# Down projections in runs of four instead of pairs, with silu and h by halves and half of the expert results mixed from PSUM: a quantised convolution and a mixture of experts on eight cores

## The chip, the cores and the metric

The kernel runs on all eight cores of one Trainium2 chip; each core takes four of the 32 images. The metric is the time in microseconds (us) that the slowest core needs, as the device measures it; the value given is the median of three timed runs. Beside them one execution was recorded by the hardware profiler, and all rows below come from its slowest core.

A core has TensorE (PE, matrix products into PSUM; PEld is its loading of weights), VectorE (DVE), ScalarE (ACT), GpSimd (POOL) and SyncE (SP, which here only issues transfers). Each runs its own instructions in order, and they wait for one another through semaphores.

## The reference

```python
# x: (32, 64, 56, 56)
qw  = clip(round(w / mean|w|), -1, 1) * mean|w|
xs  = 127 / max|x| over (image, row, column)        # one per channel
qx  = clip(round(x * xs), -128, 127) / xs
y   = conv2d(qx, qw, 3x3, stride 1, padding 1) + bias
xn  = group_norm(y, 32 groups) * scale + shift
t   = tokens of xn                                  # 3136 per image, 64 channels
probs = softmax(t @ Wg)                             # 8 experts
gates = the two largest of probs, divided by their sum, else 0
for e in 8 experts:
    h  = silu(t @ w1[e] + b1[e]) * (t @ w3[e] + b3[e])   # 64 -> 128
    ye = h @ w2[e] + b2[e]                               # 128 -> 64
    routed += gates[:, e] * ye
shared = (silu(t @ sw1 + sb1) * (t @ sw3 + sb3)) @ sw2 + sb2
out = y + routed + shared                           # as an image again
```

Every expert is computed for every token; the gates do the choosing.

## The kernel before, in words

**First part (until about 110 us).** Each core reads all 32 images for the largest absolute value of each channel (SyncE's transfers into `amring`, VectorE's maxima), then quantises its own, and TensorE makes the convolution of images 0 and 1.

**Layout.** An image is held with its upper half in partitions 0 to 63 and its lower half in 64 to 127, 28 x 56 = 1568 positions each, cut into four tiles of 392 positions. `toka` and `tokb` hold the tokens of the two halves as a high part in partitions 0 to 63 and a low part (the rest after rounding) in 64 to 127, and `mw` holds the up weights, also high and low.

**Steps.** An image p has 36 steps k: 0 to 3 are the shared expert on the four tiles, then the eight experts of tile 0, of tile 1, and so on. In one step TensorE makes the gate values (`up_g`) and the up values (`up_u`), each for both halves and with both parts of the weights: eight products of 128 x 392 (line L1302) into two of three PSUM slots of two banks. ScalarE takes the silu of the gate slot (`silu`, L713, 128 x 784) and VectorE multiplies it with the up slot plus its bias to h (`hidden`, L1061, 128 x 784). The down projection (`down`, L1341) is two full-precision products, one for each half, side by side into one of two banks, `ye`. ScalarE evicts that with its bias to `ye_sb` (`expert_out`, L725), a ring of twelve. A shared result is added to the image on VectorE (`mix`, L1074). A routed one is multiplied by its row of gates, which a transfer has spread over the partitions (in `amring`): on VectorE (L1085) or, for half of the experts from image 1 on, on GpSimd (`gate`, L558); GpSimd adds the products to `acc` (`add`, L569), and SyncE stores a finished tile. Some rows of the trace name `mstage` for h, `ye_sb` or a product: a part of these rings lies in that buffer.

**Order.** The order on each engine is written out by hand: a function `body` of each engine goes through the steps, and constants say in which step a piece stands. `downs` says which down projections follow the ups of step k: in image 0 those of step k - 2 one by one until step 13, then, and in all other images, the two of steps k - 3 and k - 2 in every odd step. Those of the last two steps of image 3 stand behind its last step.

**The next image.** While image p goes through its steps, image p + 1 is prepared beside them: mean and variance (`group_mean`, `group_var`, two small products), normalised tokens in high and low (`apply`, `t_high`, `t_low`), eight routing products (`route`, L1236), the logits turned (`logits`, L1246), a chain of twelve VectorE operations that finds the two largest (`top2`, L976 to L1008), a tanh, seven operations for the gates, and the gates as rows (`gate_rows`, L1257). These rows are stored to `gates_d` and loaded from there, spread over the partitions, by SyncE (L450, L456). Image 0 does this for itself in its own steps 3 to 12. Behind the last step of images 0 and 1 stands the convolution of image p + 2 (L1167).

## Time and profile before

| | before |
|---|---|
| median of three timed runs | 494.91 us (494.27 to 495.02) |
| profiled execution | 491.2 us, its span 489.7 us |
| cores' spans | 486.3 to 489.7 us |
| TensorE busy | 391.2 us (80%), 2102 products |
| VectorE busy | 343.0 us (70%), 445 instructions |
| ScalarE busy | 260.3 us (53%), 364 instructions |
| GpSimd busy | 218.3 us (45%), 227 instructions |

The span is the time from the first to the last instruction of the slowest core; the profiled execution's own time is a little longer, since it also holds what lies around it. In the rows a start and a length are in microseconds from the span's start, L1302 is line 1302 of the kernel before, "out<-in" names what is written and read, "x8" counts instructions, and brackets hold idle time ahead of an instruction and what ended it. TensorE's products overlap: the length of one product is not the distance to the next. TensorE's granted clock is in the highest tenth in all of the 40 slices of the page.

### The profile page before, as it was taken

The page shows a single profiled execution, that of the slowest core. Times are in us where ns is not written, and L with a number is a line of the kernel's source. Part 1 is how long each engine was busy: PE and PEld are TensorE (multiplying, and loading weights), DVE is VectorE, ACT ScalarE, POOL GpSimd, SP SyncE. Part 2 cuts the span into 40 slices and gives each one's busy share as a digit, 9 for nine tenths or more (in the row PEclk, how much of TensorE's full clock was granted, in tenths as well). Part 3 has the DMA queues.
Part 4 walks back from the last instruction along what each step waited for, and adds up shares of the span by engine and source line. Part 5 has one row for each costly group of instructions (what it writes and reads, how often), then busy time and mean ns, then how long its engine had stood idle before and what let it go on. Part 6 is the DMA issues. An engine that isn't in the chain of part 4 may idle for free.

```text
span 489.7 us, 8256 instructions; the slowest of 8 cores (486.3 to 489.7 us)
## 1 busy us (share of the span) xinstructions
PE 391.2 (80%) x2102; PEld 290.1 (59%) x2102; DVE 343.0 (70%) x445; ACT 260.3 (53%) x364; POOL 218.3 (45%) x227
## 2 busy tenths in 40 slices
PE   0000004998997999999989999999899999999994
PEld 0000004996665766687657767867667767767762
DVE  1587677756778899828696994377969865565465
ACT  0010000557675766546767665468566666666663
POOL 6010600050000467826466667135656673466764
PEclk9999999999999999999999999999999999999999
DMA  7999999340006508506706360083061408406510
GB/s 213 300 326 323 333 336 316 120 125 2 0 1 155 118 22 210 133 25 150 197 1 150 82 133 19 9 216 64 2 150 49 101 25 194 88 17 133 131 35 17
DMA packets 12844, 61.46 MB, mean 126 GB/s; under 512 B 2816, under 2 KB 5504, under 8 KB 10624
## 3 DMA queue, kind: packets, MB, share of 16 engines
q1 hardware_dynamic: 10992, 59.01, 44.2%
q10 hardware_dynamic: 1808, 1.93, 1.4%
q8 instruction: 19, 0.31, 0.3%
q14 instruction: 25, 0.20, 0.2%
HBM read 54.91 MB, written 3.61 MB: 120 GB/s over the span
## 4 chain that ended last, share of the span: by engine, by line
PE 65%; DMA 14%; DVE 9%; issue 5%; ACT 5%; SPq 0%; DVEq 0%; POOL 0%; POOLq 0%; ACTq 0%
PE slot L1302 39%; PE ye L1341 18%; DMA amring<-in_x 14%; PE slot L1167 6%; DVE amall L794 3%; ACT s L713 2%; DVE h L1061 2%; PE ye L1236 1%; ACT tokb L637 1%; DVE mstage L1061 1%; DVE tokb L957 1%; ACT toka L637 1%; DVE prod L1085 1%; PE ye L1246 1%; DVE toka L957 0%
## 5 line engine op out<-in xcount | busy, mean ns | idle before, releaser
L1302 PE MATMUL slot<-toka,mw 128*128 128x392 f32 x576 | 206.0, 358 | 7.0 <-DVE h L1061 4.3
L1302 PE MATMUL slot<-tokb,mw 128*128 128x392 f32 x576 | 196.5, 341 | 0.0
L1061 DVE SCALAR_TENSOR_TENSOR h<-slot,b_sb,s 128x784 f32<-128x784 f32 x108 | 111.3, 1031 | 92.5 <-ACT s L713 91.8
L713 ACT ACTIVATE s<-slot,b_sb 128x784 f32<-128x784 f32 x144 | 131.8, 915 | 54.7 <-PE slot L1302 52.9
L1302 PEld LDWEIGHTS slot<-toka,mw 128*128 128x128 f32 x576 | 108.1, 188 | 56.2 <-issue 51.9
L569 POOL TENSOR_TENSOR acc<-acc,prod 128x392 f32<-128x392 f32 x70 | 74.8, 1069 | 139.6 <-DVE prod L1085 138.0
L1302 PEld LDWEIGHTS slot<-tokb,mw 128*128 128x128 f32 x576 | 108.5, 188 | 0.0
L1341 PE MATMUL ye<-h,w_sb 128*64 128x392 f32 x432 | 87.6, 510 | 0.2 <-ACT yes L725 0.2
L725 ACT ACTIVATE yes<-ye,b_sb 128x392 f32<-128x392 f32 x108 | 63.4, 588 | 41.2 <-PE ye L1341 37.8
L569 POOL TENSOR_TENSOR acc<-acc,pprod 128x392 f32<-128x392 f32 x54 | 57.8, 1071 | 11.0 <-POOL pprod L558 11.0
L794 DVE TENSOR_REDUCE amall<-amring 128x1 f32<-128x1568 f32 x28 | 49.9, 1785 | 18.3 <-DMA amring<-in_x 18.0
L1341 PEld LDWEIGHTS ye<-h,w_sb 128*64 128x64 f32 x432 | 24.3, 135 | 32.1 <-issue 32.1
L1061 DVE SCALAR_TENSOR_TENSOR mstage<-slot,b_sb,s 128x784 f32<-128x784 f32 x36 | 37.1, 1029 | 7.3 <-ACT s L713 7.2
L1270 PE MATMUL ye<-half_sb 128*128 128x128 f32 x68 | 10.5, 327 | 36.3 <-DVE amall L794 35.9
L558 POOL TENSOR_TENSOR pprod<-yes,amring 128x392 f32<-128x392 f32 x35 | 37.4, 1068 | 0.0
L1265 PE MATMUL ye<-wsum,half_sb 128*128 128x1 f32 x2 | 0.6, 347 | 44.0 <-DVE wsum L805 44.0
L1085 DVE TENSOR_TENSOR prod<-yes,amring 128x392 f32<-128x392 f32 x57 | 33.3, 591 | 0.1
L1270 PEld LDWEIGHTS ye<-half_sb 128*128 128x128 f32 x68 | 10.1, 240 | 36.5 <-issue 36.5
L1341 PE MATMUL ye<-mstage,w_sb 128*64 128x392 f32 x144 | 30.0, 494 | 0.0
L653 ACT ACTIVATE q_own<-qtmp,magic_sb 128x784 fp32r<-128x784 f32 x6 | 5.6, 944 | 45.6 <-DVE qtmp L856 45.6
L1265 PEld LDWEIGHTS ye<-wsum,half_sb 128*128 128x128 f32 x2 | 0.5, 310 | 43.9 <-issue 43.9
L725 ACT ACTIVATE mstage<-ye,b_sb 128x392 f32<-128x392 f32 x36 | 20.8, 586 | 7.1 <-PE ye L1341 5.9
(111 smaller groups left out, 346.3 us busy)
## 6 DMA issues: line engine op xcount, KB each, us to landing
amring<-gates_d SPq DMA_DIRECT2D x32, 784.0 KB, 10.5
amring<-in_x SPq DMA_DIRECT2D x29, 784.0 KB, 7.9
out<-acc SPq DMA_DIRECT2D x16, 196.0 KB, 2.0
xin<-in_x SPq DMA_DIRECT2D x3, 784.0 KB, 8.3
q_oth<-q_own SPq DMA_DIRECT2D x6, 391.5 KB, 5.3
amring<-in_x SPq DMA_DIRECT2D x3, 392.0 KB, 7.0
mstage<-in_w ACTq DMA_DIRECT2D x1, 1152.0 KB, 6.2
amring<-in_x SPq DMA_DIRECT2D x2, 196.0 KB, 6.6
```

The source lines that it names most:

```text
L558: pool.tensor_tensor(pprod[:], ye_sb[k % YE_RING][:], gb[t % 2][:, e - 1, :], ALU.mult).then_inc(mixed_p, 1)
L569: pool.tensor_tensor(acc[t][:], acc[t][:], product(p, k)[:], ALU.add).then_inc(acc_done, 1)
L637: act.activation(tok[par][a][half, part], x1[par][half, part], ACT.Identity, scale=gain[half, 0:1], bias=shift_sb[half, 0:1]).then_inc(th_ ...
L713: act.activation(s_sb[k % 2][:], g_slot(k)[:, :, 0:TN], ACT.Silu, bias=b13_sb[:, expert_of(k), 0:1]).then_inc(s_done, 1)
L725: act.activation(ye_sb[k % YE_RING][:], ye[k % 2][:, 0:TN], ACT.Identity, bias=b2_sb[:, expert_of(k):expert_of(k) + 1]).then_inc(ye_read, 1)
L794: dve.tensor_reduce(amall[:, 0, i * AM_RING + j + 1:i * AM_RING + j + 2], amring[:, j, :], AX.X, ALU.max, apply_absolute_value=True).then_ ...
L1061: dve.scalar_tensor_tensor(h_sb[k % H_RING][:], u_slot(k)[:, :, 0:TN], b13_sb[:, expert_of(k), 1:2], s_sb[k % 2][:], ALU.add, ALU.mult).th ...
L1085: dve.tensor_tensor(product(p, k)[:], ye_sb[k % YE_RING][:], gb[t % 2][:, e - 1, :], ALU.mult).then_inc(mixed_v, 1)
L1167: ins = pe.matmul(conv_out[t], cw[:, k, hl, dx].rearrange("p a c -> p (a c)"), (q_own, q_oth)[k][n % 2][:, t * TR:(t + 1) * TR, dx:dx + W] ...
L1270: pe.matmul(ye[0][:, 0:P], half_sb[:], half_sb[:], start=True, stop=True)
L1302: ins = pe.matmul(out[:, a, 0:TN], mw[:, expert_of(k), w, part, :], tok[par][a][:, tokens(k)], start=start, stop=not start)
L1341: ins = pe.matmul(ye[k % 2][a * C:(a + 1) * C, 0:TN], w2_sb[:, expert_of(k), :], h_sb[k % H_RING][:, a, :], start=True, stop=True)
```

## The change

**Down projections.** `RUN` is 4. They stand in runs behind the ups of each step k with k % 4 = 3: those of steps k - 4 to k - 1 (`downs`). A result's place in its run (0 to 3, `place_of`) says where it goes: places 0 and 1 into the two banks of the PSUM slot that the next step's ups would write (`down_bank`), places 2 and 3 into the two banks `ye`. The h ring has five buffers. Behind image 3 one down is left.

**Mixing.** In images 1 to 3 the results at places 2 and 3 are no longer evicted: VectorE adds the bias and multiplies by the gates straight from PSUM (`direct`; one operation with two of its operands in PSUM and SBUF). Those at places 0 and 1 are evicted by ScalarE and multiplied on GpSimd (`POOL_STEPS`). In image 0 all are evicted. The shared result of tile 3 is mixed in step 10.

**Halves.** In steps other than the run steps, silu and h are two instructions of 128 x 392 each (`halves`). The semaphores count halves. The up products go half by half: high and low for the first half, then high and low for the second; with that a half's silu can start earlier.

**Preparation.** The square for the variance goes to ScalarE, normalised tokens too (`xn_all`), the shift and gain to GpSimd (`affine`). The chain of the two largest stands later (`AT_TOP`), and the gates are five operations in step 34, three of them on GpSimd; their rows are made by four full-precision products instead of eight of split halves, ahead of step 0 of images 1 and 2 (`AUX_AT`).

What stands in the engines' order shows it. TensorE in image 3, before: the ups of a step (`mw`), the two downs of a pair (`w_sb`, each with two products), and the next ups.

```order
L1302 MATMUL slot<-tokb,mw 128x392
L1341 MATMUL ye<-h,w_sb 64x392 x2
L1341 MATMUL ye<-mstage,w_sb 64x392 x2
L1302 MATMUL slot<-toka,mw 128x392
L1302 MATMUL slot<-tokb,mw 128x392
```

TensorE in image 3, now, at a step with a run:

```order
L1385 MATMUL slot<-tokb,mw 128x392 x2
L1432 MATMUL slot<-h,w_sb 64x392 x4
L1432 MATMUL ye<-h,w_sb 64x392 x2
L1432 MATMUL ye<-mstage,w_sb 64x392 x2
L1385 MATMUL slot<-toka,mw 128x392 x2
L1385 MATMUL slot<-tokb,mw 128x392 x2
```

Four downs stand together, the first two of them into a slot, and the two products of a half stand next to each other.

VectorE in image 0 around step 17, where the first routed results are mixed, before (`prod` is a result times its gates, `qtmp` the quantising of image 2):

```order
L1061 SCALAR_TENSOR_TENSOR h<-slot,b_sb,s 128x784 x2
L1085 TENSOR_TENSOR prod<-yes,amring 128x392 x2
L856 TENSOR_SCALAR qtmp<-xin,xs 128x784 x2
L1061 SCALAR_TENSOR_TENSOR h<-slot,b_sb,s 128x784
L1085 TENSOR_TENSOR prod<-yes,amring 128x392
```

The same place now:

```order
L979 TENSOR_SCALAR qtmp<-xin,xs 128x784
L1137 SCALAR_TENSOR_TENSOR h<-slot,b_sb,s 128x392 x4
L1166 TENSOR_TENSOR prod<-yes,amring 128x392
L1137 SCALAR_TENSOR_TENSOR h<-slot,b_sb,s 128x392 x2
L1166 TENSOR_TENSOR prod<-yes,amring 128x392
L1137 SCALAR_TENSOR_TENSOR mstage<-slot,b_sb,s 128x784
```

The quantising moved ahead of the first mix, and h stands in halves; that of step 19, a run step, is whole (its buffer lies in `mstage`).

VectorE in image 1, a part of the chain of the two largest (`eq`, `mx`, `oh`, `lg`) between h and the mixes, before:

```order
L1061 SCALAR_TENSOR_TENSOR h<-slot,b_sb,s 128x784
L985 TENSOR_REDUCE mx<-eq 98x32
L988 TENSOR_TENSOR oh<-eq,mx 98x256
L991 SCALAR_TENSOR_TENSOR lg<-oh,lg 98x256
L1061 SCALAR_TENSOR_TENSOR h<-slot,b_sb,s 128x784
L1085 TENSOR_TENSOR prod<-yes,amring 128x392
```

The same chain now:

```order
L1163 SCALAR_TENSOR_TENSOR prod<-ye,b_sb,amring 128x392 x2
L1137 SCALAR_TENSOR_TENSOR mstage<-slot,b_sb,s 128x392 x2
L1137 SCALAR_TENSOR_TENSOR h<-slot,b_sb,s 128x392 x4
L1082 SCALAR_TENSOR_TENSOR lg<-oh,lg 98x256
L1085 TENSOR_REDUCE m<-lg 98x32
L1088 TENSOR_TENSOR dl<-m 98x32
L1137 SCALAR_TENSOR_TENSOR h<-slot,b_sb,s 128x784
```

The chain's pieces stand in other steps than before, and the mixes behind a run read `ye`, which is PSUM, with the bias.

The diff, cut to its core:

```diff
...
-BATCH_FROM = 14
...
-AT_TOP, AT_TANH = (19, 19, 19, 21, 21, 21, 23, 23, 23, 25, 25, 25), 24
-AT_GATES = 27, 27, 27, 29, 29, 29, 31
...
+AT_TOP, AT_TANH = (23, 26, 26, 27, 27, 30, 30, 30, 31, 31, 31, 34), 31
+AT_GATES = 34, 34, 34, 34, 34
+GATES_ON_POOL = 2, 3, 4
+AT_SHARED = 10
...
+RUN = 4
...
+H_RING = RUN + 1
...
-               (_n, "logits"): (_n - 1, AT_LOGITS), (_n, "gates"): (_n, 0)}
+               (_n, "logits"): (_n - 1, AT_LOGITS), (_n, "gates"): (_n, 0 if _n == N_IMG - 1 else -1)}
...
+def place_of(k):
+    return (k + 1) % RUN
+def run_of(k):
+    return k + RUN - place_of(k)
 def mix_at(p, k):
-    at = k + LAG
-    if p == 0:
-        at = FIRST_SHARED + k if k < TILES else max(k + LAG, FIRST_MIX + (k - TILES) * SLOPE // 8)
-    return at
-def batched(p, k):
-    return p > 0 or k >= BATCH_FROM
+    if p == 0 and k < TILES:
+        return FIRST_SHARED[k]
+    if p == 0 and k < STEPS - 1:
+        at = max(run_of(k) + 1, FIRST_MIX + (k - TILES) * 3 // 4)
+        return at if at < STEPS else STEPS - 1 if k < STEPS - 3 else at - 3
+    return AT_SHARED if k == TILES - 1 else run_of(k)
 def downs(p, k):
-    if not batched(p, k):
-        return [(p, k - 2)] if k >= 2 else []
-    if k % 2 == 0:
+    if k % RUN != RUN - 1:
         return []
-    return [(p, m) if m >= 0 else (p - 1, m + STEPS) for m in (k - 3, k - 2)]
-POOL_STEPS = [k for k in range(STEPS) if k >= TILES and expert_of(k) % 2 == 0]
+    return [(p, m) if m >= 0 else (p - 1, m + STEPS) for m in range(k - RUN, k) if p or m >= 0]
+def halves(k):
+    return k % RUN != RUN - 1
+POOL_STEPS = [k for k in range(STEPS) if k >= TILES and place_of(k) < 2]
...
-    return k in POOL_STEPS and not in_tail(p, k) and (p > 0 or expert_of(k) % 4 == 0)
-V_MIXES = [(p, k) for p in range(N_IMG) for k in range(STEPS) if not on_pool(p, k)]
+    return k in POOL_STEPS and not in_tail(p, k)
+def direct(p, k):
+    return p > 0 and not on_pool(p, k) and k != TILES - 1
...
-            p, k = AUX_AT[n, what]
-            return ye[1 if p < 0 else (k + 1) % 2]
+            return ye[1]
+        def down_bank(k):
+            place = place_of(k)
+            if place < 2:
+                return slot[2 * (run_of(k) + 1) % 3][:, place, :]
+            return ye[place - 2]
+        def h_ring(p, k):
+            return h_sb[(STEPS * p + k) % H_RING]
...
+        def wait_bank(engine, kk):
+            if kk < 0:
+                return
+            p, k = divmod(kk, STEPS)
+            if direct(p, k):
+                engine.wait_ge(mixed_v, mix_count(p, k))
+            else:
+                engine.wait_ge(ye_read, evict_count(p, k))
...
+            def xn_all(n, par, j):
+                part = slice(j * POS // NH, (j + 1) * POS // NH)
+                act.wait_ge(affine_done, n + 1)
+                if j == 0:
+                    act.wait_ge(tl_done, tok_parts(n - 1, TILES, 1))
+                    if n == 1:
+                        act.wait_ge(q_done, XH * 2)
+                act.activation(xn[:, part], x1[par][:, part], ACT.Identity,
+                               scale=gain[:, 0:1], bias=shift_sb[:, 0:1]).then_inc(xn_done, 1)
...
-                act.wait_ge(g_done, kk + 1)
-                if kk > 1:
-                    act.wait_ge(h_done, kk - 1)
-                act.activation(s_sb[k % 2][:], g_slot(k)[:, :, 0:TN], ACT.Silu, bias=b13_sb[:, expert_of(k), 0:1]
-                               ).then_inc(s_done, 1)
+                for a in range(2) if halves(k) else [slice(0, 2)]:
+                    done = 2 * kk + (a + 1 if halves(k) else 2)
+                    act.wait_ge(g_done, done)
+                    if kk > 1:
+                        act.wait_ge(h_done, done - 4)
+                    act.activation(s_sb[k % 2][:, a], g_slot(k)[:, a, 0:TN], ACT.Silu,
+                                   bias=b13_sb[:, expert_of(k), 0:1]).then_inc(s_done, 1 if halves(k) else 2)
...
+                before = [m for m in range(kk - YE_RING, -1, -YE_RING) if not direct(*divmod(m, STEPS))]
+                if before:
+                    q, m = divmod(before[0], STEPS)
+                    act.wait_ge(mixed(q, m), mix_count(q, m))
+                act.activation(ye_sb[k % YE_RING][:], down_bank(k)[:, 0:TN], ACT.Identity,
...
-                dve.wait_ge(u_done, kk + 1)
-                dve.wait_ge(s_done, kk + 1)
-                if kk >= H_RING:
-                    dve.wait_ge(y_done, kk + 1 - H_RING)
-                dve.scalar_tensor_tensor(h_sb[k % H_RING][:], u_slot(k)[:, :, 0:TN], b13_sb[:, expert_of(k), 1:2],
-                                         s_sb[k % 2][:], ALU.add, ALU.mult).then_inc(h_done, 1)
+                for a in range(2) if halves(k) else [slice(0, 2)]:
+                    done = 2 * kk + (a + 1 if halves(k) else 2)
+                    dve.wait_ge(u_done, done)
+                    dve.wait_ge(s_done, done)
+                    if kk >= H_RING:
+                        dve.wait_ge(y_done, kk + 1 - H_RING)
+                    dve.scalar_tensor_tensor(h_ring(p, k)[:, a], u_slot(k)[:, a, 0:TN], b13_sb[:, expert_of(k), 1:2],
+                                             s_sb[k % 2][:, a], ALU.add, ALU.mult
+                                             ).then_inc(h_done, 1 if halves(k) else 2)
...
+                straight = direct(p, k)
+                if straight:
+                    dve.wait_ge(y_done, kk + 1)
                 else:
+                    dve.wait_ge(ye_read, evict_count(p, k))
+                if e == 0 and p:
+                    dve.wait_ge(stored[t], 16 * p)
+                if e:
                     dve.wait_ge(gb_in[t % 2], 64 * p + 32 * (t // 2 + 1))
                     if added_before(p, k, PROD_RING):
                         dve.wait_ge(acc_done, added_before(p, k, PROD_RING))
-                    dve.wait_ge(ye_read, kk + 1)
-                    dve.tensor_tensor(product(p, k)[:], ye_sb[k % YE_RING][:], gb[t % 2][:, e - 1, :], ALU.mult
-                                      ).then_inc(mixed_v, 1)
+                out, other, op = ((product(p, k)[:], gb[t % 2][:, e - 1, :], ALU.mult) if e else
+                                  (acc[t][:], x1[par][:, t * TN:(t + 1) * TN], ALU.add))
+                if straight:
+                    dve.scalar_tensor_tensor(out, down_bank(k)[:, 0:TN], b2_sb[:, e:e + 1], other, ALU.add, op
+                                             ).then_inc(mixed_v, 1)
+                else:
+                    dve.tensor_tensor(out, ye_sb[k % YE_RING][:], other, op).then_inc(mixed_v, 1)
...
-                    for m, part in enumerate((gt_hi, gt_lo)):
-                        ins = pe.matmul(aux(n, "gates")[0:GRP * E, b * RB:(b + 1) * RB],
-                                        part[:, b * GRP:(b + 1) * GRP, :].rearrange("p g e -> p (g e)"), ident_r[:],
-                                        start=(m == 0), stop=(m == 1))
+                    ins = pe.matmul(aux(n, "gates")[0:GRP * E, b * RB:(b + 1) * RB],
+                                    gt[:, b * GRP:(b + 1) * GRP, :].rearrange("p g e -> p (g e)"), ident_sb[:],
+                                    start=True, stop=True)
...
-            def up(out, par, k, w, part, start):
-                for a in range(2):
+            def up(out, par, k, w, a):
+                for part in (HIGH, LOW):
                     ins = pe.matmul(out[:, a, 0:TN], mw[:, expert_of(k), w, part, :], tok[par][a][:, tokens(k)],
-                                    start=start, stop=not start)
+                                    start=(part == HIGH), stop=(part == LOW))
                 return ins
...
-                up(g_slot(k), par, k, GATE, HIGH, start=True)
-                up(g_slot(k), par, k, GATE, LOW, start=False).then_inc(g_done, 1)
+                for a in range(2):
+                    if (k >= 2 or not conv_before) and STEPS * p + k >= 2:
+                        pe.wait_ge(h_done, 2 * (STEPS * p + k - 2) + a + 1)
+                    if k % RUN == 0 and not (k == 0 and conv_before):
+                        wait_bank(pe, STEPS * p + k - 1 - RUN + a)
+                    up(g_slot(k), par, k, GATE, a).then_inc(g_done, 1)
...
             def down(p, k, at):
-                kk = STEPS * p + k
-                pe.wait_ge(h_done, kk + 1)
-                pe.wait_ge(aux_read, aux_before(*at))
-                if kk > 1:
-                    pe.wait_ge(ye_read, kk - 1)
+                kk, place = STEPS * p + k, place_of(k)
+                before = STEPS * at[0] + at[1] - 1
+                if place < 2 and before < STEPS * N_IMG:
+                    pe.wait_ge(h_done, 2 * before + place + 1)
+                if place >= 2:
+                    wait_bank(pe, kk - RUN)
+                if place == 3:
+                    pe.wait_ge(aux_read, aux_before(*at))
+                pe.wait_ge(h_done, 2 * (kk + 1))
                 for a in range(2):
-                    ins = pe.matmul(ye[k % 2][a * C:(a + 1) * C, 0:TN], w2_sb[:, expert_of(k), :],
-                                    h_sb[k % H_RING][:, a, :], start=True, stop=True)
+                    ins = pe.matmul(down_bank(k)[a * C:(a + 1) * C, 0:TN], w2_sb[:, expert_of(k), :],
+                                    h_ring(p, k)[:, a, :], start=True, stop=True)
                 ins.then_inc(y_done, 1)
...
```

## Rows read from the trace of the kernel before

**Rows 1.** Page, the chain that ended last: its shares by engine.
```profile
PE 65%; DMA 14%; DVE 9%; issue 5%; ACT 5%; SPq 0%; DVEq 0%; POOL 0%; POOLq 0%; ACTq 0%
```

**Rows 2.** Chain of waits in order of time: start us, length us, what.
```profile
205.94 9.05 PE slot L1167 x48
214.99 1.41 PE slot L1302 x8
...
302.48 9.04 PE slot L1167 x48
311.52 1.42 PE slot L1302 x8
...
398.79 1.61 PE slot L1302 x8
```

**Rows 3.** TensorE's timeline in image 1: start us, length us, engine, line, operation.
```profile
266.04 0.45 PE L1302 MATMUL slot<-toka,mw 128*128 128x392 f32 x1
...
268.85 0.34 PE L1302 MATMUL slot<-tokb,mw 128*128 128x392 f32 x1
269.12 0.88 PE L1341 MATMUL ye<-h,w_sb 128*64 128x392 f32 x4
...
270.59 0.44 PE L1302 MATMUL slot<-toka,mw 128*128 128x392 f32 x1
270.87 0.34 PE L1302 MATMUL slot<-tokb,mw 128*128 128x392 f32 x1
```

**Rows 4.** TensorE's timeline in image 0, around one single down projection.
```profile
125.87 0.34 PE L1302 MATMUL slot<-tokb,mw 128*128 128x392 f32 x1
...
126.95 0.45 PE L1302 MATMUL slot<-toka,mw 128*128 128x392 f32 x1
```

**Rows 5.** TensorE's timeline: the routing products for image 2, ahead of and at their end.
```profile
256.30 0.42 PE L1236 MATMUL ye<-toka,wg_r 128*128 128x392 f32 x1 [0.89 <-DVE tokb L957]
...
257.64 0.34 PE L1236 MATMUL ye<-tokb,wg_r 128*128 128x392 f32 x1
```

**Rows 6.** Groups by line and shape: busy us, mean ns of one | idle before, releaser.
```profile
L713 ACT ACTIVATE s<-slot,b_sb 128x784 f32<-128x784 f32 x144 | 131.8, 915 | 54.7 <-PE slot L1302 52.9 <-DVE h L1061 1.1 <-DVE mstage L1061 0.3
L1061 DVE SCALAR_TENSOR_TENSOR h<-slot,b_sb,s 128x784 f32<-128x784 f32 x108 | 111.3, 1031 | 92.5 <-ACT s L713 91.8
...
L569 POOL TENSOR_TENSOR acc<-acc,prod 128x392 f32<-128x392 f32 x70 | 74.8, 1069 | 139.6 <-DVE prod L1085 138.0
L725 ACT ACTIVATE yes<-ye,b_sb 128x392 f32<-128x392 f32 x108 | 63.4, 588 | 41.2 <-PE ye L1341 37.8 <-issue 0.4
...
L1085 DVE TENSOR_TENSOR prod<-yes,amring 128x392 f32<-128x392 f32 x57 | 33.3, 591 | 0.1
...
L666 ACT ACT_TABLE_LOAD x1 | 1.3, 1283 | 34.6 <-DMA rev_sb<-in_rev 34.6
```

**Rows 7.** TensorE's timeline: first up product of image 0, last of image 3.
```profile
110.48 0.34 PE L1302 MATMUL slot<-toka,mw 128*128 128x392 f32 x1
...
479.38 0.34 PE L1302 MATMUL slot<-tokb,mw 128*128 128x392 f32 x1
```

**Rows 8.** VectorE's timeline: one operation of the routing chain, image 0 and 1.
```profile
130.66 0.42 DVE L988 TENSOR_TENSOR oh<-eq,mx 98x256 f32<-98x256 f32 x1
...
271.58 1.14 DVE L988 TENSOR_TENSOR oh<-eq,mx 98x256 f32<-98x256 f32 x1
```

**Rows 9.** SyncE's and VectorE's timelines: image 0's gates stored, loaded, first used; page, DMA issues.
```profile
146.67 0.47 SPq L450 DMA_DIRECT2D gates_d<-gT  x1
148.86 3.35 SPq L456 DMA_DIRECT2D amring<-gates_d  x4
...
162.02 1.03 DVE L1085 TENSOR_TENSOR prod<-yes,amring 128x392 f32<-128x392 f32 x2
...
amring<-gates_d SPq DMA_DIRECT2D x32, 784.0 KB, 10.5
```

**Rows 10.** VectorE's timeline at the end: the last two additions.
```profile
486.14 1.23 DVE L1094 TENSOR_TENSOR acc<-acc,prod 128x392 f32<-128x392 f32 x2
```

331 lines of the change are left out of this document (167 added, 164 removed).

## The prediction, made before the changed kernel had run

> **What bounds the kernel now.** I read the shares of the chain first: TensorE is 65% of it, every other engine under 10%, and the 14% of transfers is the first 90 us, which the change leaves alone [rows 1]. Then the chain in time for the stages: the first up product of image 0 starts at 110.48 and the last of image 3 ends its pitch at 479.56 [rows 7], with the convolutions of images 2 and 3 between [rows 2]. That makes 95.46 us for image 0, 87.49 and 87.27 for images 1 and 2 (convolution taken off), 80.77 for image 3.
>
> Then TensorE's timeline in a steady stretch. Two steps and their pair of down projections recur every 4.55 us (266.04 to 270.59), and up products follow one another at 0.18 (16 of them, 266.04 to 268.85, the first taking 0.28) [rows 3]. From the last up of a group to the first one behind the downs it is 1.74 with two downs [rows 3], and 1.08 with one [rows 4]. So a further down costs 0.66, and of the 1.74 what is neither pitch (0.18) nor two downs (1.32) is 0.24. The first up behind downs is followed after 0.28 instead of 0.18 (270.59, 270.87), 0.10 more. **Each change from up products to downs and back therefore costs 0.34.** That is the term the change works on.
>
> 18 pairs of 4.55 are 81.9, so images 1 and 2 carry 5.6 and 5.4 beyond the pattern; image 3, which prepares nothing, has 34 downs and 288 ups between its ends, 17 x 4.55 + 16 x 0.18 = 80.2, and carries 0.5. The preparation of the next image thus costs about 5: its eight routing products 1.5 by their spacing, with 0.89 of waiting ahead of them for a token half from VectorE [rows 5], some 1 for the three other small groups, each a switch of 0.34 (an estimate), and the rest, 2.7 in image 1 and 2.4 in image 2 with that 0.89, are waits. Image 0 has 288 ups (51.8), 12 single downs at 1.00 (1.08 + 0.10 - 0.18) and 11 pairs at 1.67 (4.55 - 16 x 0.18): 82.2; with the preparation's 5 that leaves 8.2 of its 95.46 as waits.
>
> **Fewer switches.** Before there are 23 groups of downs in image 0 and 18 in each other image, after it 9 in each: 14 + 3 x 9 = 41 switches less, 4.8 us in image 0 and 3.1 in each of the others. Where the ends of the images fall, downs move too: one more lies in image 0 (-0.7), two fewer between image 3's ends (+1.3, done behind the last up).
>
> **The up products** of one half now run high, low, into one bank. The eight routing products accumulate into one bank at 0.18 [rows 5]: nothing.
>
> **The lent slot.** The first two downs of a run write the PSUM slot that the next step's ups need, so these must wait for two ScalarE evictions of 0.588 [rows 6]. A down's record lasts 0.88 from its start, which is 0.27 behind the last up's (268.85, 269.12) [rows 3]. Counted from that up's start, the first down's result is there at 1.15, the second's at 1.8, the evictions end at 1.75 and 2.4, and the next ups are due at 1.74 + 2 x 0.66 = 3.06: 0.6 to spare, at nothing. If ScalarE comes late by a whole silu of 0.915 [rows 6], the ups wait 0.3 a run, 11 in all.
>
> **Halves.** In three of four steps silu and h are split. A split is 2 x 0.588 - 0.915 = 0.26 on ScalarE and, priced by the multiply of the same size, 2 x 0.591 - 1.031 = 0.15 on VectorE [rows 6]. Per run of four ScalarE then has 0.915 + 6 x 0.588 + 2 x 0.588 = 5.6 and VectorE 1.031 + 6 x 0.591 + 2 x 0.591 = 5.8 of a run's 8.76 (9.10 less 0.34): beside TensorE, at nothing. Cover is thinnest in the three steps without downs, 1.44 each against 1.18 on either engine. The halved h and the mix straight from PSUM are operations that no row shows; I bound both by 0.5 (half of 1.03) and 0.62, and take 0.59.
> The Trainium skill (VectorE: DVE Perf Modes, "The TRN2 errata — SBUF-src ops pay a fixed extra latency per instruction") says that each instruction pays a fixed cost, which speaks against halving, and advises tiles of 512 elements or more. Its fixed 120 and 172 cycles for a PSUM source are 0.125 and 0.143 us a split, against 0.15 and 0.26 by the rows; by the rule the two sums would be 5.7 and 5.3, and still hidden.
>
> **Mixing from PSUM** takes half the evictions off ScalarE in images 1 to 3 (two a run, 18 x 0.588 = 10.6 an image) and frees nothing on the path. It doesn't read two operands from SBUF, which is the form that stretches while GpSimd runs: the same routing operation takes 0.42 in image 0 and 1.14 in image 1 [rows 8]. GpSimd gets four sums and two products a run, 6 x 1.07 = 6.4 of 8.76 [rows 6]: hidden.
>
> **Gates.** The gates' rows are now made by full-precision products, one switch more an image, -0.3 in each of four. The chain that makes them for the next image ends in step 34 on GpSimd instead of step 31; store and load fall into the convolution and the first steps, the first mix comes only behind step 7's run, 8 x 1.44 + 8 x 0.66 = 16.8 us in: nothing. In image 0 they are stored at 146.67 and loaded from 148.86 on, with 10.5 us to landing, so the last pieces are there at about 159.5; the first mix starts at 162.02 [rows 9]. In the new order the first mix stands right behind the h halves of step 17, whose ups with fewer switches end at 110.48 + 18 x 1.44 + 15 x 0.66 + 4 x 0.34 + the 8.2 of waits = 155.9, with an h half 156.5. **VectorE then waits, with step 18's h queued behind the mix, and TensorE behind h: a new wait of 2.9** (nothing, if the gates, whose last operations keep to steps 10 and 11, come earlier by the eight switches saved by then, 2.7; I take the upper end, since their chain on VectorE and not TensorE sets them).
>
> **Waits.** In image 0 I keep the 8.2, less one wait of 0.9 as in [rows 5] ahead of its routing, add the 2.9, and have 10.2, so -2.0. The bounds: 5, with no wait for gates and a third of the old waits gone, and 14.5, if the chain's six wide operations take 1.14 instead of 0.42 there too [rows 8], 6 x 0.72 = 4.3. In images 1 and 2 the tokens come steps earlier than their use (high and low from step 3 on, routing at 20), which removes the 0.89 and its like; the chain's four pieces at steps 26 to 31 cost about 1.3: +1.4 and +1.1, bounded by 0 and 2.7.
>
> **Edges.** The deviation's square goes to ScalarE, in a form no row shows. At best its table is at hand (0); else a load of 1.283 [rows 6] there and back in each of four images, 10.3. I take 0, since the one load in the trace serves everything ScalarE does. At the end one more down lies behind the last up, but the final sums are shared out better; now the last two end 487.37, 7.8 behind the ups' end [rows 7, 10], and I count 7.5.
>
> **Sum.** Image 0: 4.8 - 0.7 - 0.3 - 2.0 = 1.8. Image 1: 3.1 + 1.4 - 0.3 = 4.2. Image 2: 3.1 + 1.1 - 0.3 = 3.9. Image 3: 3.1 + 1.3 - 0.3 + 0.3 = 4.4. Together 14.3. The profiled execution took 491.2, which becomes 476.9; the timed median of 494.91 becomes 480.6: **481**. The three timed runs lie 3.1 to 3.8 above the profiled one, and I carry that distance over.
>
> **Rivals.**
> *B: VectorE or ScalarE becomes the bound in the steps without downs.* A split that costs 0.1 more than I take makes 1.28 of 1.44, and the direct mixes push it over once a run. For: 5.8 of 8.76 is before the preparation's own operations. Against: 92.5 us of idle time ahead of h now [rows 6]. 0.2 per run is 36 x 0.2 = 7.2: 488.
> *C: gates late in every image.* The three-step delay and the landing of 10.5 [rows 9] reach the first mix in images 1 to 3 as in image 0, 3 x 2.9 = 8.7: 489. Against: those 16.8 us between.
> *D: the change doesn't do what it says.* If the 0.34 belongs to each down's own wait for its h and not to the switch, four downs pay what two pairs pay, 13.9 comes back: 494.5, no change. Against: the second down of a pair costs 0.66, without any of it [rows 3, 4].
> *E: slower, by GpSimd.* Its six operations a run decide from 9.10 / 6 = 1.52 each on; now they take 1.07. At 1.55, a run takes 9.3, 0.54 over 8.76; in 32 runs that mix, 17 us: 498. For: one engine keeps half of all mixes. Against: 1.07 holds alone and beside VectorE [rows 6].
> *F: table loads for the square*, 10.3: 491.
>
> **Chances.** Forecast 0.55, B 0.17, C 0.07, D 0.06, E 0.10, F 0.05. The forecast's own range is 475 (image 0's waits at 5) to 486 (the lent slot late in half of the runs). The whole range takes in B and C: 475 to 490. A measurement here can tell 0.2%, 1 us, from no change. Faster: the forecast, B, C and F, and a little of D that gains from the waits, 0.85; same: D, 0.05; slower: E, 0.10.
>
> **What would show it.** One run of four every 8.76 us in images 1 to 3, and 1.74 + 2 x 0.66 = 3.06 around it; evictions of the first two downs ending before the next ups; h halves near 0.59; GpSimd at 1.07; an idle VectorE ahead of image 0's first mix of about 3 us; no second table load. Wrong would be: idle TensorE inside the three steps without downs (B), ahead of the ups behind a run (lent slot, E), or at step 7 of images 1 to 3 (C).

## The result: 476.97 us, 3.6% faster

The changed kernel takes 476.97 us (median of 4 runs, 475.97 to 478.10) beside 494.59 for the kernel before in the same job: a ratio of 0.9645, with a 95% interval of 0.9629 to 0.9661. Run once more in another job it had 0.9651 (0.9635 to 0.9668). The gain is 17.6 us; 14.3 were predicted, and 476.97 lies inside the range. Ratios, here and below, leave out executions in which the cores of half the chip ran some per cent longer at a lower granted clock, while the times are medians of all.

The page of the changed kernel, its busy times and the chain that ended last:

```profile
PE 379.7 (80%) x2102; PEld 300.2 (63%) x2102; DVE 338.4 (71%) x505; ACT 249.2 (52%) x426; POOL 238.0 (50%) x256
...
PE 70%; DMA 17%; DVE 6%; issue 3%; ACT 2%; POOL 1%; POOLq 0%; DVEq 0%; SPq 0%; ACTq 0%
```

TensorE is still what the end waits for, and more so: 70% against 65% [rows 1], because its waits for VectorE and ScalarE shrank (9% and 5% of the chain before, 6% and 2% now). The share of transfers rose from 14% to 17%: on the slowest core the chain now leads through the load of image 0's gates. Its chain in time, on the slowest core; the line L1385 is now that of the up products, L1432 that of the downs, L1248 that of the convolution:

```profile
205.72 9.04 PE slot L1248 x48
...
297.19 9.05 PE slot L1248 x48
...
388.61 1.62 PE slot L1385 x8
...
398.32 5.90 PE slot L1385 x32
...
407.00 5.90 PE slot L1385 x32
412.91 1.47 PE slot L1432 x8
414.37 1.32 PE ye L1432 x8
415.69 5.95 PE slot L1385 x32
```

32 up products, then a run of four downs, recur every 8.68 to 8.69 us (398.32, 407.00, 415.69). TensorE's timeline gives the ends of the stages:

```profile
111.59 0.52 PE L1385 MATMUL slot<-toka,mw 128*128 128x392 f32 x2
...
464.78 0.52 PE L1385 MATMUL slot<-tokb,mw 128*128 128x392 f32 x2
```

| stage (slowest core, us) | before | after | change | predicted |
|---|---|---|---|---|
| start to first up product | 110.5 | 111.6 | +1.1 | 0 |
| image 0, to the convolution | 95.46 | 94.13 | -1.3 | -1.8 |
| convolution and image 1 | 96.54 | 91.47 | -5.1 | -4.2 |
| convolution and image 2 | 96.31 | 91.42 | -4.9 | -3.9 |
| image 3, to its last up product | 80.77 | 76.53 | -4.2 | -4.1 |
| behind it, to the last addition | 7.8 | 7.5 | -0.3 | -0.3 |

The stages before are those of [rows 2] and [rows 7]; the last product after starts 0.18 behind the start of its row of two, and its pitch ends 0.18 later, at 465.14. The start isn't known to be the change's doing: over the cores of all profiles it lies between 107.1 and 112.4. Images 1 to 3 are the same on all eight cores to 0.5 us. Image 0 isn't: 90.7 to 91.6 on six cores, 93.9 and 94.1 on two, and one of these two is the slowest core.

The groups of instructions that answer to [rows 6]:

```profile
L836 ACT ACTIVATE s<-slot,b_sb 128x392 f32<-128x392 f32 x216 | 115.2, 584 | 47.8 <-PE slot L1385 35.7 <-DVE h L1137 8.2 <-DVE mstage L1137 2.6
L1137 DVE SCALAR_TENSOR_TENSOR h<-slot,b_sb,s 128x392 f32<-128x392 f32 x174 | 100.7, 621 | 36.5 <-ACT s L836 33.8 <-PE slot L1385 2.3 <-issue 0.2
L661 POOL TENSOR_TENSOR acc<-acc,prod 128x392 f32<-128x392 f32 x62 | 65.1, 1050 | 9.9 <-DVE prod L1166 1.3
L647 POOL TENSOR_TENSOR pprod<-yes,amring 128x392 f32<-128x392 f32 x51 | 58.2, 1140 | 71.5 <-ACT yes L849 50.6 <-DMA amring<-gates_d 17.2
...
L1163 DVE SCALAR_TENSOR_TENSOR prod<-ye,b_sb,amring 128x392 f32<-128x392 f32 x48 | 28.9, 622 | 7.8 <-PE ye L1432 7.1
L1166 DVE TENSOR_TENSOR prod<-yes,amring 128x392 f32<-128x392 f32 x10 | 8.0, 807 | 3.0 <-DMA amring<-gates_d 3.0
...
L788 ACT ACT_TABLE_LOAD x1 | 1.3, 1283 | 36.1 <-DMA rev_sb<-in_rev 36.1
```

A half of silu takes 584 ns, a half of h 621, a product straight from PSUM 622; the same product from SBUF, which is left in image 0, takes 807 in the row shown instead of 591. GpSimd's idle time ahead of its sums of VectorE's products fell from 139.6 to 9.9 us: it works beside VectorE now and hardly waits for it. It waits for ScalarE's evictions instead, 50.6 us ahead of its own products.

### The profile page after: what moved, and what is told of

The parts are those of the page before. It is cut to its first block, busy times and chain, and to the rows that moved or that the text cites. A ratio compares the mean times of both kernels' runs of the same rounds, so it can differ in the third digit from the quotient of the medians.

```text
span 474.9 us, 9092 instructions; the slowest of 8 cores (470.2 to 474.9 us)
## 1 busy us (share of the span) xinstructions
PE 379.7 (80%) x2102; PEld 300.2 (63%) x2102; DVE 338.4 (71%) x505; ACT 249.2 (52%) x426; POOL 238.0 (50%) x256
## 4 chain that ended last, share of the span: by engine, by line
PE 70%; DMA 17%; DVE 6%; issue 3%; ACT 2%; POOL 1%; POOLq 0%; DVEq 0%; SPq 0%; ACTq 0%
PE slot L1385 41%; DMA amring<-in_x 14%; PE slot L1432 10%; PE ye L1432 9%; PE slot L1248 7%; DVE amall L917 3%; DMA amring<-gates_d 2%; PE ye L1320 1%; DVE h L1137 1%; DVE amall L948 1%; ACT s L836 1%; PE ye L1330 1%; PE ye L1340 1%; POOL pprod L647 0%; ACT yes L849 0%
## 5 line engine op out<-in xcount | busy, mean ns | idle before, releaser
L836 ACT ACTIVATE s<-slot,b_sb 128x392 f32<-128x392 f32 (+1 forms) x252 | 148.1, 631 | 67.2 <-PE slot L1385 53.5
L1137 DVE SCALAR_TENSOR_TENSOR h<-slot,b_sb,s 128x392 f32<-128x392 f32 (+1 forms) x203 | 130.6, 679 | 53.2 <-ACT s L836 47.7
L1385 PE MATMUL slot<-toka,mw 128*128 128x392 f32 x576 | 155.3, 351 | 3.8 <-DVE tokb L1058 1.9
L1385 PE MATMUL slot<-tokb,mw 128*128 128x392 f32 x576 | 150.6, 342 | 0.0
L1385 PEld LDWEIGHTS slot<-toka,mw 128*128 128x128 f32 x576 | 101.8, 188 | 27.2 <-issue 26.5
L1385 PEld LDWEIGHTS slot<-tokb,mw 128*128 128x128 f32 x576 | 104.6, 188 | 2.4 <-issue 2.1
L647 POOL TENSOR_TENSOR pprod<-yes,amring 128x392 f32<-128x392 f32 x51 | 58.2, 1140 | 71.5 <-ACT yes L849 50.6
L1432 PE MATMUL slot<-h,w_sb 128*64 128x392 f32 x232 | 47.1, 516 | 2.6 <-DVE h L1137 2.5
L1432 PE MATMUL ye<-h,w_sb 128*64 128x392 f32 x232 | 45.0, 498 | 0.0
L849 ACT ACTIVATE yes<-slot,b_sb 128x392 f32<-128x392 f32 x56 | 32.6, 587 | 17.7 <-PE slot L1432 15.8
L1137 DVE SCALAR_TENSOR_TENSOR mstage<-slot,b_sb,s 128x392 f32<-128x392 f32 (+1 forms) x49 | 31.5, 679 | 12.1 <-ACT s L836 11.6
L1163 DVE SCALAR_TENSOR_TENSOR prod<-ye,b_sb,amring 128x392 f32<-128x392 f32 x48 | 28.9, 622 | 7.8 <-PE ye L1432 7.1
L1432 PEld LDWEIGHTS ye<-h,w_sb 128*64 128x64 f32 x232 | 17.2, 139 | 22.1 <-issue 22.1
L1432 PEld LDWEIGHTS slot<-h,w_sb 128*64 128x64 f32 x232 | 14.5, 137 | 21.1 <-issue 20.9
```

Of the source, the lines that this page charges most:

```text
L647: pool.tensor_tensor(pprod[:], ye_sb[k % YE_RING][:], gb[t % 2][:, e - 1, :], ALU.mult).then_inc(mixed_p, 1)
L836: act.activation(s_sb[k % 2][:, a], g_slot(k)[:, a, 0:TN], ACT.Silu, bias=b13_sb[:, expert_of(k), 0:1]).then_inc(s_done, 1 if halves(k) el ...
L849: act.activation(ye_sb[k % YE_RING][:], down_bank(k)[:, 0:TN], ACT.Identity, bias=b2_sb[:, expert_of(k):expert_of(k) + 1]).then_inc(ye_rea ...
L1137: dve.scalar_tensor_tensor(h_ring(p, k)[:, a], u_slot(k)[:, a, 0:TN], b13_sb[:, expert_of(k), 1:2], s_sb[k % 2][:, a], ALU.add, ALU.mult). ...
L1163: dve.scalar_tensor_tensor(out, down_bank(k)[:, 0:TN], b2_sb[:, e:e + 1], other, ALU.add, op).then_inc(mixed_v, 1)
L1385: ins = pe.matmul(out[:, a, 0:TN], mw[:, expert_of(k), w, part, :], tok[par][a][:, tokens(k)], start=(part == HIGH), stop=(part == LOW))
```

## The experiments

**The kernel before, once more.** No edit.

> The kernel before, unchanged, once more. The profiled execution of before lay 3.4 us under the timed median, that of the changed kernel on its median. Theory: the distance lies ahead of the first up product, in the transfers of the first 90 us, which vary between executions; this profile then has the same image stages within 0.3 us (95.4, 87.6, 87.4 and 80.8 on the slowest core) and a first up product 1 to 3 us later than at 110.4. Rival: the images themselves vary; then their stages differ from the first profile by more than 0.5 us each. Time in both cases 494 to 495.

Measured: 493.43 (ratio 1.0004, 0.9988 to 1.002). Its profiled execution took 492.1. Images 1 to 3 are within 0.1 us of the first profile on every core, and the first up products come at 107.9 to 110.8 over the cores, against 107.1 to 110.5; image 0 is 95.3 to 95.4 on seven cores and 96.9 on one, which is the slowest (the first profile had 96.4 and 96.9 on two cores, neither of them its slowest). So the theory isn't shown, and of the rival only that image 0 can be 1.5 longer on a core. The kernel before ran between 490.9 and 495.7 over all jobs, its medians between 492.6 and 494.6: the profile that the prediction used was of an execution at the low end. What else a slower execution spends its time on stays open.

**Each run of four cut in two.** Two up products stand between the second and the third down; the other engines' order stays.

```diff
 for a in range(2):
+    if a == 1:
+        for q, m in downs(p, k):
+            if place_of(m) < 2:
+                down(q, m, (p, k))
     up(u_slot(k), par, k, UP, a)
```

> The changed kernel with each run of four cut in two: the downs at places 0 and 1 stand ahead of the last two up products of the run step, those at places 2 and 3 behind them. The work, the slots and the order on the other engines stay. Theory (the cost belongs to the change from ups to downs and back): each of the 36 runs costs 0.34 more, the four-step period goes from 8.70 to 9.04, the time from 477 to 489. Rival D (each down pays its own wait, and the gain comes from the halves or the moved preparation): period 8.70, time 477.

Measured: 494.03, ratio 1.0033 (1.0006 to 1.006): all of the gain was gone, and a little more. TensorE's timeline in image 3, at two runs in succession:

```profile
419.51 1.54 PE L1436 MATMUL slot<-h,w_sb 128*64 128x392 f32 x8
...
421.52 0.88 PE L1436 MATMUL ye<-h,w_sb 128*64 128x392 f32 x4
...
428.54 1.54 PE L1436 MATMUL slot<-h,w_sb 128*64 128x392 f32 x8
...
430.57 1.54 PE L1436 MATMUL ye<-h,w_sb 128*64 128x392 f32 x8
```

The period is 9.03 to 9.05 instead of 8.69: 0.35 a cut, where 0.34 was expected. That is the price of one more change from ups to downs and back with everything else in place, and rival D falls. The changed kernel would stand at 0.965 x 492.57 = 475.3 in this job, so 18.7 are lost, of which 36 cuts are 12.6. A part of the rest came where the cut delays the run step's h by the 1.5 us of the first two downs: VectorE's queue moves with it, and the routing products wait 1.57 in image 1 where they waited for nothing:

```profile
268.07 0.41 PE L1320 MATMUL ye<-toka,wg_r 128*128 128x392 f32 x1 [1.57 <-DVE prod L1163]
```

Images 1 and 2 grew by 6.5 and 6.3, of which 3.2 is nine cuts; image 3, without preparation, grew by 4.5, of which 2.8 is eight cuts and 1.7 the last run's first two downs, now ahead of the last ups.

**Silu and h whole again**, downs in runs of four.

```diff
 def halves(k):
-    return k % RUN != RUN - 1
+    return False
```

> The changed kernel with silu and h whole (128 x 784) in every step, nothing else. Theory (halves let the next ups start before a whole silu and h are done): the fifth product of a step waits some 0.03 for a whole silu, as in the odd steps of before, and the two mixes behind a run push h of the next step late, 0.1 to 0.2 a run: 36 x 0.15 = 5, so 480 to 484. Rival (halves only cost, 0.2 on VectorE and 0.25 on ScalarE a split, and hide nothing): 477 or a little less.

Measured: 499.61, ratio 1.0135 (1.0118 to 1.0151): slower than the kernel before. The theory had the direction, not the size: 0.96 a run, not 0.15. TensorE and VectorE in image 3:

```profile
417.25 0.60 PE L1385 MATMUL slot<-toka,mw 128*128 128x392 f32 x2 [0.25 <-DVE h L1137]
...
420.73 1.54 PE L1432 MATMUL slot<-h,w_sb 128*64 128x392 f32 x8 [0.36 <-DVE mstage L1137]
...
416.07 1.03 DVE L1137 SCALAR_TENSOR_TENSOR h<-slot,b_sb,s 128x784 f32<-128x784 f32 x1 [1.34 <-ACT s L836]
417.50 1.03 DVE L1137 SCALAR_TENSOR_TENSOR h<-slot,b_sb,s 128x784 f32<-128x784 f32 x1 [0.39 <-ACT s L836]
419.45 1.03 DVE L1137 SCALAR_TENSOR_TENSOR mstage<-slot,b_sb,s 128x784 f32<-128x784 f32 x1 [0.92 <-ACT s L836]
```

VectorE is idle ahead of every one of these h, and TensorE waits for them all the same. It isn't VectorE's load that binds but the length of the way: ups, then a silu of 0.915, then an h of 1.03, and only then is the slot free for the ups two steps on. In pairs every other step has 1.56 us of downs in which this way ends; in runs of four three steps of 1.43 stand without them. Halves shorten the way by half of each. Images 1 to 3 grew by 6.9, 7.0 and 7.7.

**Halves alone, in the kernel before.** Up products half by half, silu and h in two instructions of 128 x 392 each, downs in pairs; the semaphores count halves.

```diff
-act.activation(s_sb[k % 2][:], g_slot(k)[:, :, 0:TN], ACT.Silu, ...)
+for a in range(2):
+    act.activation(s_sb[k % 2][:, a], g_slot(k)[:, a, 0:TN], ACT.Silu, ...)
...
-dve.scalar_tensor_tensor(h_sb[k % H_RING][:], u_slot(k)[:, :, 0:TN], ...)
+for a in range(2):
+    dve.scalar_tensor_tensor(h_sb[k % H_RING][:, a], u_slot(k)[:, a, 0:TN], ...)
...
```

> The kernel before with one part of the change alone: up products half by half, silu and h in halves in every step, downs in pairs as before. Theory (in the pair pattern only the 0.03 in odd steps is a wait for a whole silu, and a part of the preparation's waits): 1 to 3 us faster, 491 to 493 beside 494. Rival (the splits cost 0.2 on VectorE and 0.25 on ScalarE each, 144 of them, and nothing waits for them): 0 to 3 us slower.

Measured: 491.34, ratio 0.997 (0.9957 to 0.9982): 1.5 us faster, as the theory had it. Images 1 to 3 get shorter by 0.6, 0.5 and 0.4, image 0 longer by about 1 on six cores. So the halves are worth 1.5 us with pairs and some 24 us with runs of four (ratio 1.0135 without, 0.9645 with them).

**All results evicted in images 1 to 3**, none mixed straight from PSUM but the last four.

```diff
 def direct(p, k):
-    return p > 0 and not on_pool(p, k) and k != TILES - 1
+    return in_tail(p, k)
```

> The changed kernel with the straight mixing from PSUM taken back: in images 1 to 3 the results at places 2 and 3 are evicted by ScalarE too (588 ns each) and multiplied by VectorE from SBUF; only the last four results of image 3 stay as they are. Theory A (as in the prediction: it frees nothing on the path): within 1 us of the changed kernel. Theory B (after e4_whole: the path from ups over silu and h back to the slot has little to spare behind a run): two more evictions stand ahead of the next step's silu, and the mixes take 0.8 to 1.0 from SBUF as in image 0 instead of 0.62; 0.2 to 0.5 a run, 27 runs: 5 to 13 us slower.

Measured: 525.64, ratio 1.0634 (1.0614 to 1.0654): 49 us slower than the changed kernel, nearly four times what theory B allowed. The group of VectorE's products, and behind it a stretch of image 1 in the timelines of VectorE and TensorE:

```profile
L1166 DVE TENSOR_TENSOR prod<-yes,amring 128x392 f32<-128x392 f32 x40 | 42.7, 1096 | 24.2 <-ACT yes L849 21.1 <-DMA amring<-gates_d 3.1
...
L1166 DVE TENSOR_TENSOR prod<-mstage,amring 128x392 f32<-128x392 f32 x22 | 27.8, 1293 | 11.6 <-ACT mstage L849 11.6
```

```profile
246.09 2.65 DVE L1166 TENSOR_TENSOR prod<-mstage,amring 128x392 f32<-128x392 f32 x2 [1.56 <-ACT mstage L849]
248.77 1.68 DVE L1058 TENSOR_TENSOR tokb<-xn,tokb 64x784 fp32r<-64x784 f32 x1
250.47 1.16 DVE L1137 SCALAR_TENSOR_TENSOR h<-slot,b_sb,s 128x392 f32<-128x392 f32 x2
...
251.25 0.60 PE L1385 MATMUL slot<-toka,mw 128*128 128x392 f32 x2 [2.11 <-DVE h L1137]
...
252.26 0.85 PE L1385 MATMUL slot<-toka,mw 128*128 128x392 f32 x2
252.91 0.85 PE L1385 MATMUL slot<-tokb,mw 128*128 128x392 f32 x2
```

The product takes 1.1 to 1.3 on average instead of 0.622, and a token half of 0.97 takes 1.68 (as another one does in the changed kernel): operations with two operands from SBUF, while GpSimd works through its own two products and the sums. VectorE also waits 1.56 for the eviction ahead of the pair of products, against at most 0.83 for the downs themselves in the changed kernel, and here both products stand ahead of the token half, which in the changed kernel stands ahead of them. All of it is in front of the next step's h. And then the clock: after a stretch (247 to 251) in which TensorE was busy for 2.13 of 4 us, its granted clock over the next 6 us is 0.72 of full speed, a part of that time at the lower of its two levels (1.2 of 2.4 GHz), and up products stand 0.33 apart instead of 0.18 (252.26 to 252.91 for two). The windows of that core show it: the length, the busy time (and instructions) of TensorE, its weight loads, VectorE, ScalarE and GpSimd, then the granted clock, the DMA share and GB/s:

```profile
247.00:251.00 4.00, 2.13 (x11) 1.38 (x9) 3.94 (x4) 2.35 (x5) 3.51 (x3) 1.00 0.01 2
251.00:257.00 6.00, 5.75 (x22) 4.77 (x24) 3.64 (x7) 3.13 (x4) 1.34 (x2) 0.72 0.00 0
```

Images 1 and 2 grew by 18 to 24 us, and image 3, which prepares nothing, by 6.7; how much of it is the clock's isn't told apart. The Trainium skill (SBUF — State Buffer, "SBUF: two separate sides") says that a VectorE operation with two SBUF operands and a GpSimd operation that reads SBUF take a shared pair of ports in turns and never both at once; the 1.1 to 1.3 here beside GpSimd, and the 0.622 from PSUM, agree with it.

**ScalarE's part of that alone.** VectorE mixes from PSUM as in the changed kernel, and ScalarE waits for the two downs and copies something of the same size that nobody reads.

```diff
...
+elif place_of(m) >= 2 and not in_tail(q, m):
+    act.wait_ge(y_done, STEPS * q + m + 1)
+    act.activation(spare[place_of(m) - 2], w2_sb[...][:, 0:TN], ACT.Identity, bias=b2_sb[:, 0:1])
```

> The changed kernel with the load of e5_evict_all on ScalarE alone: in images 1 to 3 it waits for the downs at places 2 and 3 and then does an operation of the same size for each (a copy that nobody reads), while VectorE still mixes straight from PSUM. Theory B1 (e5_evict_all was slow because VectorE's products from SBUF took 1.1 to 1.3 instead of 0.62 beside a busy GpSimd, ahead of the next h): 0 to 5 us slower than the changed kernel. Theory B2 (it was slow because two more evictions stand ahead of the next silu): over 20 of its 49 us are here too, 497 or more.

Measured: 478.34, ratio 0.9707 (0.9688 to 0.9726): 0.6% above the changed kernel's 0.9645 and 0.9651, some 3 us of the 49; images 1 and 2 grew by 1.5 each and image 3 by nothing. Two more operations stand behind each run, the one shown and one like it of 16.2 us:

```profile
L892 ACT ACTIVATE wq<-w_sb,b_sb 128x392 f32<-128x392 f32 x26 | 16.2, 625 | 0.9
```

They are no small load, 32 us, and TensorE hardly sees them. B2 falls: what was lost lies on VectorE. B1's own cause, the longer product, isn't shown by this alone: how much is its, how much the wait for the eviction, the place ahead of the token half and the clock behind them isn't told apart.

**The chain of the two largest, in the two steps behind a run.**

```diff
-AT_TOP, AT_TANH = (23, 26, 26, 27, 27, 30, 30, 30, 31, 31, 31, 34), 31
+AT_TOP, AT_TANH = (24, 24, 24, 25, 25, 28, 28, 28, 29, 29, 29, 32), 31
```

> The changed kernel with the chain of the two largest in the two steps behind a run (24, 25, 28, 29 and 32) instead of steps 23, 26, 27, 30, 31 and 34; same operations, and its end two steps earlier. Theory (VectorE has room for chain operations of 0.4 to 1.1 us only in the steps that don't hold the two straight mixes): 1 to 2 us of waiting of TensorE in each of the three images that prepare another, 3 to 6 us slower. Rival (VectorE is idle a third of the time, so the place doesn't matter): within 1 us.

Measured: 487.17, ratio 0.9855 (0.9838 to 0.9872): 10 us slower than the changed kernel, more than the theory's 6. Images 1 and 2 grew by 3.3 and 3.4, image 0 by 4 to 5 on the cores without late gates. VectorE in image 1, and TensorE's waits there:

```profile
274.40 1.16 DVE L1137 SCALAR_TENSOR_TENSOR h<-slot,b_sb,s 128x392 f32<-128x392 f32 x2 [0.62 <-ACT s L836]
275.48 0.41 DVE L1067 TENSOR_REDUCE m<-lg 98x32 f32<-98x256 f32 x1
275.99 1.03 DVE L1070 TENSOR_TENSOR eq<-lg,m 98x256 f32<-98x256 f32 x1
277.13 1.06 DVE L1073 TENSOR_TENSOR eq<-eq,rev_sb 98x256 f32<-98x256 f32 x1
278.11 1.15 DVE L1137 SCALAR_TENSOR_TENSOR h<-slot,b_sb,s 128x392 f32<-128x392 f32 x2
...
278.87 0.59 PE L1385 MATMUL slot<-toka,mw 128*128 128x392 f32 x2 [1.50 <-DVE h L1137]
```

Three operations of the chain take 2.5 us between two h, and the second h is 1.5 late. Behind a run GpSimd is busy with the results it just got, and of the two operations that last 1.03 and 1.06 here, the first took 0.41 in step 26 of the changed kernel (the second 1.06 there too). The place decides, with VectorE idle a third of the time.

**Tile 0's gates loaded first, in image 0.**

```diff
 load_gates(0, 0, 0)
+sp.wait_ge(gb_in[0], 32)
 load_gates(0, 0, 1)
```

> The changed kernel with one wait more on SyncE: in image 0 the gates of tile 1 are loaded only once those of tile 0 have landed. Theory (the first mix waits for gates that share the transfer engines with tile 1's): tile 0's gates land about 5 us after issue instead of 10 to 12, VectorE's wait ahead of the first mix (1.8 us on core 1, 3.0 on core 2) goes, the run behind step 19 loses its 1.4 us (core 1) or 4.3 us (cores 2 and 6) of waiting, and the slowest core gains 2 to 4: 473 to 475. Rival (the landing is latency and not shared): no change, 477, or up to 1 us slower if tile 1's gates come late for the mixes of step 23.

Measured: 473.62, ratio 0.9617 (0.9594 to 0.964). The time is as the theory had it, its reason is only half right. In the changed kernel VectorE waited for the gates on core 1 and on core 2, the slowest, as follows:

```profile
159.02 0.57 DVE L1166 TENSOR_TENSOR prod<-yes,amring 128x392 f32<-128x392 f32 x1 [1.83 <-DMA amring<-gates_d]
...
160.69 0.57 DVE L1166 TENSOR_TENSOR prod<-yes,amring 128x392 f32<-128x392 f32 x1 [2.98 <-DMA amring<-gates_d]
```

With tile 0's gates alone, the first mix on the slowest core still waits, until 11 us behind the issue:

```profile
146.44 12.44 SPq L520 DMA_DIRECT2D amring<-gates_d  x4
...
157.83 0.57 DVE L1167 TENSOR_TENSOR prod<-yes,amring 128x392 f32<-128x392 f32 x1 [2.10 <-DMA amring<-gates_d]
```

Over the cores the landing comes 9.8 to 11.4 us behind the first issue, against 10.3 to 12.2 in the changed kernel, so little of these 11 us is shared with tile 1's load. Gone are the latest landings and, on the two slowest cores, the lower clock that followed them (shown below, with the gates in image 0): image 0 is 90.2 to 91.8 on all eight.

**The first mix one step later, in image 0**, behind step 18's h, and the others after it a little closer together; the load as in the changed kernel.

```diff
-FIRST_SHARED, FIRST_MIX = (11, 13, 14, 15), 17
+FIRST_SHARED, FIRST_MIX = (11, 13, 14, 15), 18
...
-at = max(run_of(k) + 1, FIRST_MIX + (k - TILES) * 3 // 4)
+at = max(run_of(k) + 1, FIRST_MIX + (k - TILES) * 11 // 16)
-return at if at < STEPS else STEPS - 1 if k < STEPS - 3 else at - 3
+return at if at < STEPS else STEPS - 1 if k < STEPS - 3 else at - 2
```

> The changed kernel with one edit: in image 0 the first routed mix stands in step 18 behind its h instead of step 17, the others follow at 11/16 of a step each instead of 3/4. Theory (the gates land at 158.6 to 160.7, about the same in every arrangement of their loads, and only what is queued behind the waiting mix makes TensorE wait): the stall behind step 19 (1.4 on the quick cores, 4.3 where gates land late) goes, 1.5 to 3.5 on the slowest core: ratio 0.958 to 0.962 against 0.965 of the changed kernel. Rival: the same wait comes back two steps later; 0.965.

Measured: 473.92, ratio 0.9616 (0.9598 to 0.9633). VectorE still waits 1.3 to 1.4 for the same gates on the two slowest cores, but with step 18's h ahead of the mix, and TensorE's run behind step 19 takes its 2.88 without a wait on the slowest. Image 0 is 90.2 to 91.5 on all cores; on the slowest 0.6 came back around step 20 and 1.3 in step 26. The theory holds: a late transfer costs what is queued behind the instruction that waits for it.

**Tile 0 first, and the logits' products in a run.** The second edit moves a small group of full-precision products from step 21, where it stood alone, into the run of step 23.

```diff
-AT_QUANT, AT_ROUND, AT_ROUTE, AT_LOGITS = (3, 23), (15, 26), 20, 21
+AT_QUANT, AT_ROUND, AT_ROUTE, AT_LOGITS = (3, 23), (15, 26), 20, 23
-AT_TOP, AT_TANH = (23, 26, 26, ...
+AT_TOP, AT_TANH = (25, 26, 26, ...
...
```

> The changed kernel with two edits: tile 0's gates loaded alone first (as e3_tile0_first, which took 473.6 beside 492.6 of before), and the logits' products moved from step 21 into the run step 23, with the first operation of the chain two steps later. Theory (a switch costs 0.34 wherever it is paid): the logits' own switch goes in the three images that prepare another, 1.0 us, so 0.002 under the ratio of e3_tile0_first and 0.008 under that of the changed kernel. Rival: the fourth down of that run now waits for ScalarE to evict the logits, and the chain starts late; no gain over e3_tile0_first, or up to 1 slower.

Measured: 475.62, ratio 0.9623 (0.9606 to 0.964) beside 0.9651 of the changed kernel in the same job, and no better than tile 0 first alone. Images 1 and 2 got shorter by 0.04 and 0.06. The group cost 0.73 alone (0.63 and the slow first up behind it), and the run that took it in grew by 0.66: its own switch was worth 0.07, not 0.34. "A switch costs 0.34 wherever it is paid" falls; the price holds for the downs.

**Image 0's mixes put by a table**, the first in step 18, the others away from the chain's steps, on top of that.

```diff
+FIRST_ROUTED = {5: 18, 6: 19, 9: 20, 10: 21, 13: 24, 14: 24, 17: 25, 18: 28, 21: 28, 22: 29, 25: 32, 26: 32, 29: 33, 30: 35}
...
+    if p == 0 and k in FIRST_ROUTED:
+        return FIRST_ROUTED[k]
...
```

> The kernel of f1_logits_in_run (tile 0's gates first, logits in the run of step 23), and in image 0 VectorE's mixes put by a table: the first one in step 18, behind that step's h, and the others in steps without operations of the chain (20, 21, 24, 25, 28, 29, 32, 33) as far as the ring allows. Theory (in image 0 TensorE waits for an h that stands behind a mix that waits for its gates, and in steps 26 to 31 for an h behind a mix and the chain): image 0 falls from 90 to 91.4 to 88 to 89.5 on every core, the time to 473 to 474, ratio 0.957 to 0.959. Rival (GpSimd is full in image 0, 48 operations of 1.07 from the gates' landing on, and the mixes only feed it): the wait goes to the gates of image 1, whose last operations GpSimd does; no change from f1_logits_in_run, 0.962.

Measured: 477.83, ratio 0.9697 (0.967 to 0.9723): slower than the changed kernel. Neither theory had the reason. On the slowest core the run behind step 19 has no wait, but the mix moved to step 33 is the first of tile 3, and its gates aren't there yet:

```profile
201.97 0.80 DVE L1170 TENSOR_TENSOR prod<-yes,amring 128x392 f32<-128x392 f32 x1 [3.25 <-DMA amring<-gates_d]
...
203.56 2.88 PE L1436 MATMUL slot<-h,w_sb 128*64 128x392 f32 x8 [3.38 <-DVE mstage L1141]
```

TensorE waits 3.38, and then its granted clock falls: two downs (x8) take 2.88 instead of 1.54, and over 203 to 215 the clock is 0.75. Image 0 took 98.4 on that core.

## Why the prediction was right, and where it was not

- **The time.** 480.6 forecast, 476.97 measured. Between the profiled executions it was 491.2 to 476.8, 14.4 against the forecast 14.3; but these are slowest cores of one execution each. That the two meet is in part luck: the start came 1.1 later and image 0 gave 0.5 less than forecast, images 1 and 2 together gave 1.9 more. The step that failed is the last of the sum: that the profiled execution's distance of 3.7 from the median of 494.91 carries over. That of before lay at the low end of its runs, that of after lies on its median, so the timed gain is 3 us larger than the sum. What varies between executions wasn't found.
- **The switch.** Predicted 0.34, measured 0.35 by the cut runs. But a run of four saved 0.41 over two pairs (9.10 by [rows 3], 8.69 now): the term was short by 0.07. In an odd step of the kernel before one up product came 0.21 behind its predecessor instead of 0.18:

```profile
428.60 0.34 PE L1302 MATMUL slot<-tokb,mw 128*128 128x392 f32 x1
428.78 0.37 PE L1302 MATMUL slot<-toka,mw 128*128 128x392 f32 x1
428.99 0.35 PE L1302 MATMUL slot<-tokb,mw 128*128 128x392 f32 x1
```

  I read it as the up values waiting for the previous step's whole silu. With the halves alone two steps and their pair take 4.52 instead of 4.55, 0.06 over two pairs: so 0.35 of the 0.41 is the switch and 0.06 the halves, which the sum had at nothing. Over nine runs it makes 0.6 an image, and most of what images 1 and 2 gained beyond the forecast.
- **The lent slot**, at nothing: right. The run takes 2.88 beyond the pitch, four downs and the 0.24, with no wait for the two evictions in images 1 to 3. Image 0 has one, 0.95 on the slowest core, where ScalarE came late because it waited itself for the routing chain on VectorE.
- **Halves**, at nothing: right as a cost (584 and 621 ns, 0.59 taken), and missed as what they are. The sum treated them as an edit to be hidden. They are the condition of the runs: without them a run takes 0.96 more, and the saving of 0.41 turns into a loss of 0.55. The rows for it were there, 0.915 and 1.031 in line behind 1.44 of ups, but I added the engines' work per run and not the way of one step. A split costs 2 x 0.621 - 1.032 = 0.21 on VectorE, and it is off the path. (The rule of the Trainium skill, VectorE: DVE Perf Modes, "The TRN2 errata — SBUF-src ops pay a fixed extra latency per instruction", spoke against halving; by its 120 cycles a split was estimated at 0.125, the measurement is above it, and the halves pay all the same.)
- **Mixing from PSUM "frees nothing on the path"**: wrong in the new order. It held for the rows of before, where GpSimd sat idle waiting for VectorE's products (139.6 us, [rows 6]): 48 of the 74 fell wholly into its idle time and took 0.55 to 0.57; of the other 26 three took 1.2 to 1.4. A run hands GpSimd two results at once, and products from SBUF beside it take 1.1 to 1.3, while those from PSUM keep to 0.61 to 0.63. The prediction named that form and its stretch, [rows 8], and priced nothing by it.
- **The gates in image 0**: a new wait of 2.9 was predicted at that mix. VectorE waits 1.83 on core 1 and 2.98 on the slowest, and the run behind step 19 starts 1.4 and 2.6 late. On core 1 that is all. On the slowest the run then takes 4.48 instead of 2.78 at a lower granted clock, 0.57 and then 0.79, and 4.3 are lost in all. The load in the chain, TensorE's wait, and the windows with columns as above:

```profile
148.94 11.66 DMA amring<-gates_d
...
162.05 2.70 PE L1432 MATMUL slot<-h,w_sb 128*64 128x392 f32 x8 [2.52 <-DVE h L1137]
...
162.00:164.00 2.00, 1.95 (x8) 0.98 (x10) 1.97 (x4) 0.40 (x1) 1.65 (x3) 0.57 1.05 232
164.00:168.00 4.00, 4.00 (x20) 2.38 (x17) 0.75 (x1) 2.61 (x6) 3.65 (x4) 0.79 0.43 88
```

  The place and the wait were right; the 1.7 of the clock was no term of the sum, and the sum took one number for all cores. On six of eight TensorE lost 0.7 to 1.9, and image 0 gained 3.8 us and more; on the slowest it gained 1.3 where 1.8 was forecast. Without this stretch that is 5.6 where the sum had 4.7, so on this core two misses offset each other.
- **The gates' rows** as full-precision products: 0.3 predicted, 0.46 measured behind step 0 of image 3 (0.45 beyond the pitch before, 0.91 now). A size that was off.
- **The chain and the tokens**: 1.4 and 1.1 less waiting was forecast for images 1 and 2, and it was about 1.9 in each: TensorE's waits there fell from 2.0 to at most 0.1, and the 1.3 expected for the chain's later steps didn't come. With halves alone 1.6 of these waits stay; whether the moved preparation or the runs removed them isn't told apart, as no run takes the moves to other engines back. That the chain's steps can cost 10 us was not in the sum.
- **The rivals.** B's place was seen (three steps without downs), not its mechanism: not the engines' load but the length of one step's way, and the change holds just the edits that keep it away. D: the cut runs cost 0.35 each, with the same downs. C: no wait for gates in images 1 to 3. E: GpSimd's operations took 1.05 to 1.14, far from 1.52. F: one table load, as before.

## What to carry to other kernels

Price a regrouping by the way of one item through the engines, not by each engine's load: a stretch of 1.43 us a step with silu and h in line behind it needed them in halves here, with both engines idle 30 to 50% of the time. Parts of a change don't add up: halves alone gave 0.3%, the change without halves lost 1.4%, the change without the mixes from PSUM lost 6.3%, and the whole gave 3.6%. And where an instruction must wait for a transfer, look first at what stands behind it: moving the first mix behind one more h, with the others a little closer, gave as much (ratio 0.9616) as loading its gates alone first (0.9617), both a little better than the changed kernel's 0.9645 and 0.9651, so far as the intervals tell them apart.

## What the runs showed of the hardware

Behind a wait of TensorE the granted clock fell in some executions and not in others. It fell to 0.57 over 2 us and 0.79 over 4 behind a wait of 2.5 (the changed kernel, image 0), to 0.72 over 6 behind 2.1 (all results evicted), and to 0.75 over 12 behind 3.4 (the mixes moved); up products then stood up to 0.33 apart instead of 0.18. But in the second profile of the changed kernel, on core 4, two downs behind a wait of 2.8 took their usual 1.54:

```profile
163.00 1.54 PE L1432 MATMUL slot<-h,w_sb 128*64 128x392 f32 x8 [2.81 <-DVE h L1137]
```

What decides between the two isn't shown. A VectorE product of two SBUF operands took 0.55 to 0.57 in GpSimd's idle time and 1.1 to 1.3 on average with GpSimd busy, one from PSUM 0.62 beside it. The load of the first tile's gates lands 10 to 12 us behind its first issue, alone or with another of its size right behind it; that other one lands 17 to 18 behind its own. And the 0.35 for leaving the up products and coming back belongs to the downs: for the small group of logits products it was 0.07.
